# Two attentions with 16-wide heads: another order of SyncE's transfers, keys stacked ahead of queries, rows of ones by a transfer, mask work moved

## Chip, cores, metric

One core of one Trainium2 chip runs the whole program. The metric is device time in microseconds (us), median of the runs.

## What is computed

Four layers of attention and feed-forward on x [4, 512, 256] with a context of [4, 1024, 256]. The change touches the attentions of layer 1 and layer 2 only, which share one function:

```
L1 (q, k with biases)             L2 (mask_SxS2_bk0, no biases)
qh = LN(x) Wq^T + bq              q  = LN(x) Wq^T
kh = ctx Wk^T + bk                k  = ctx Wk^T
vh = ctx Wv^T + bv                v  = ctx Wv^T
scores = qh kh^T / 16             logits = where(mask, q k^T / 4, -1e9)
out = softmax(scores) vh          weights = softmax(logits), zero where masked
x = x + out Wo^T + bo             x = x + (weights v) Wo^T
```

Both have 16 heads of 16 columns, 512 queries and 1024 keys for each of 4 batches.

## The kernel before, in words

`head_attention` (from L911) is called for L1 and L2. A head has only 16 columns, so q and k are each split into three bf16 parts (`split`, L1007; hi, mid, lo), and six products of parts (`HEAD_TERMS`) are stacked along the 96 rows (`ROWS`) of `kst` and `qst`: one bf16 matmul over 96 rows gives scores of f32 precision. The split parts go to DRAM (`store`, L1029) and come back stacked (`stack`, L1051 for keys, L1053 for queries): 12 transfers for a group of four heads, six of 128 KB and six of 64 KB, each to 16 partitions. One split on GpSimd takes a cast of 1.04 us, a subtraction of 2.13 us, and both again.

The work is cut into `SLOTS` = 16 slots, slot s being batch b = s // 4 and head group g = s % 4, and each slot into 16 units. In unit w TensorE makes 128x1024 scores (L1240; in L2 the mask is added by a second matmul, L1243), ScalarE takes their exponential (L1307), and four products with V follow (L1255). Ahead of that, TensorE computes the scores of slot s + 1 the other way round (L1187) and VectorE takes the row maxima (L1373; L1370 in L2), 32 per slot. Their negatives are split in three (`negate`), transposed by TensorE (L1192), copied to `nT` (L1377), and written by three transfers (`negated`, L1060) to rows 96 to 98 of `qst`. Against them stand rows of ones in `kst`, so that the score matmul subtracts the maximum. TensorE's first score matmul of each slot waits for these three transfers.

After a slot, ScalarE empties the products into `osb`; SyncE takes the row sums (L1067), VectorE inverts them ("invert", L1360), and SyncE sends them to DRAM (L1069) and back as rows (L1074). The four steps are one function, `inverses`. GpSimd multiplies (`divided`, L1154 to L1159), and TensorE applies Wo ("y", L1226).

Three orders are written by hand. `first` is the work ahead of slot 0, `script` puts each later job (projections k and q, transposed rows xT, v, y, invert) at a unit, and SyncE's block lists its transfers one after another. SyncE stops at every wait, so what is behind a wait is issued later. For slot s SyncE does `inverses(s - 1)`, then the stores of the next batch's parts, then `stack(s + 3)`, then `negated(s + 1)`. Ahead of slot 0 it stores all three chunks of batch 0 (two of keys, one of queries), waits for all of them, stacks group 0, loads Wo, stacks groups 1 to 3, and only then comes to `negated(0)`.

GpSimd fills the rows of ones with a memset of 32 x 16384 (L1127) behind its first split. In L2 the mask is read and turned into bias tiles (VectorE L1420, L1421, L1424; TensorE L1266) ahead of the first projection, and the chunks share one buffer (`NB` = 1); L1 has two.

## Time and profile before

| what | us |
|---|---|
| median of 3 runs | 3467.8 (3457.25 to 3470.24) |
| profiled execution, its time | 3462.93 |
| its span | 3461.2 |
| L1 attention, in the span | 576 to 1206 |
| L2 attention, in the span | 1570 to 2286 |
| TensorE matmuls busy | 2923.6 (84%) |
| VectorE busy | 1542.2 (45%) |
| ScalarE busy | 1170.5 (34%) |
| GpSimd busy | 863.0 (25%) |

The stages follow one another with a barrier between, so a microsecond saved inside one attention is a microsecond of the whole. A busy share is a mean over stages with different limits; what an attention waits for is read in its own stretch.

### The profile page before, as it was taken

The page shows a single profiled execution, that of the slowest core. Times are in us where ns is not written, and L with a number is a line of the kernel's source. Part 1 is how long each engine was busy: PE and PEld are TensorE (multiplying, and loading weights), DVE is VectorE, ACT ScalarE, POOL GpSimd, SP SyncE. Part 2 cuts the span into 40 slices and gives each one's busy share as a digit, 9 for nine tenths or more (in the row PEclk, how much of TensorE's full clock was granted, in tenths as well). Part 3 has the DMA queues.
Part 4 walks back from the last instruction along what each step waited for, and adds up shares of the span by engine and source line. Part 5 has one row for each costly group of instructions (what it writes and reads, how often), then busy time and mean ns, then how long its engine had stood idle before and what let it go on. Part 6 is the DMA issues. An engine that isn't in the chain of part 4 may idle for free. (4 is left out here: it accounts for less than half of the span.)

```text
span 3461.2 us, 43464 instructions
## 1 busy us (share of the span) xinstructions
PE 2923.6 (84%) x15120; PEld 1706.6 (49%) x15172; DVE 1542.2 (45%) x3802; ACT 1170.5 (34%) x2231; POOL 863.0 (25%) x723
## 2 busy tenths in 40 slices
PE   6988887589888779993899999955979898978998
PEld 3444443123233269992233333334845555557997
DVE  2122236767667431115767667644155454432111
ACT  2121132144445523220244434531234343432332
POOL 0000002322120123333212120012345454533332
PEclk9999998699899979996799999966989999988998
DMA  3000000533333069983323332151220000017997
GB/s 106 0 0 0 0 7 29 78 50 54 52 59 47 22 216 325 315 249 91 54 41 57 50 59 33 20 205 59 31 82 3 4 1 1 1 45 258 322 324 220
DMA packets 225818, 309.00 MB, mean 89 GB/s; under 512 B 32881, under 2 KB 176139, under 8 KB 225611
## 3 DMA queue, kind: packets, MB, share of 16 engines
q1 hardware_dynamic: 205114, 272.79, 29.2%
q0 software_dynamic: 20496, 33.57, 4.2%
q8 instruction: 115, 1.88, 0.2%
q14 instruction: 93, 0.75, 0.1%
HBM read 258.97 MB, written 46.66 MB: 88 GB/s over the span
## 5 line engine op out<-in xcount | busy, mean ns | idle before, releaser
L1370 DVE CUSTOM_DVE_ANT_0 PS<-PS,L2a_biasq 128x512 f32<-128x512 f32 x512 | 346.4, 711 | 159.5 <-PE PS L1187 159.5
L1373 DVE TENSOR_REDUCE L1a_mx<-PS 128x1 f32<-128x512 f32 x512 | 328.1, 684 | 122.9 <-PE PS L1187 119.6
L1307 ACT ACTIVATE L2a_ex<-PS 128x1024 f32<-128x1024 f32 x256 | 261.4, 1025 | 325.0 <-PE PS L1243 314.9
L1307 ACT ACTIVATE L1a_ex<-PS 128x1024 f32<-128x1024 f32 x256 | 255.0, 1023 | 302.5 <-PE PS L1240 301.7
L3175 POOL TENSOR_SCALAR L3a_sm<-L3a_sm,L3a_rs 128x128 f32<-128x128 f32 (+3 forms) x256 | 273.3, 1089 | 241.7 <-DVE L3a_rs L3386 241.7
L1240 PE MATMUL PS<-L2a_qst,L2a_kst 99*128 99x512 bf16 x512 | 200.3, 391 | 28.8 <-DMA L2a_qst<-L2a_nT 25.8
L1187 PE MATMUL PS<-L1a_kst,L1a_qst 96*128 96x512 bf16 x512 | 192.6, 413 | 30.6 <-DMA L1a_qst<-L1a_q_parts 29.3
L1187 PE MATMUL PS<-L2a_kst,L2a_qst 96*128 96x512 bf16 x512 | 185.6, 403 | 30.3 <-DMA L2a_qst<-L2a_q_parts 28.0
L1240 PE MATMUL PS<-L1a_qst,L1a_kst 99*128 99x512 bf16 x512 | 161.2, 399 | 47.4 <-DMA L1a_qst<-L1a_nT 47.1
L1243 PE MATMUL PS<-L2a_biask,identb 128*128 128x512 bf16 x460 | 179.3, 390 | 0.0
L1913 ACT ACTIVATE L1f_hT<-PS,L1f_b 128x128 f32<-128x128 f32 x312 | 89.3, 368 | 221.7 <-PE PS L1871 221.7
L1913 ACT ACTIVATE L3f_hT<-PS,L3f_b 128x128 f32<-128x128 f32 x312 | 89.2, 369 | 188.9 <-PE PS L1871 188.9
L1187 PEld LDWEIGHTS PS<-L1a_kst,L1a_qst 96*128 96x128 bf16 x512 | 51.0, 100 | 206.7 <-DVE L1a_mx L1373 108.9
L1255 PE MATMUL PS<-L1a_ex,L1a_v 128*32 128x512 f32 x1024 | 144.1, 637 | 7.8 <-ACT L1a_osb L1294 7.2
L1871 PEld LDWEIGHTS PS<-L3f_xgT,L3f_w 128*128 128x128 f32 x1248 | 147.3, 194 | 3.9 <-DMA L3f_w<-in_L_ffn_expert_w_dram 2.0
L1871 PEld LDWEIGHTS PS<-L1f_xgT,L1f_w 128*128 128x128 f32 x1248 | 146.9, 194 | 4.3 <-DMA L1f_w<-in_L_ffn_w_dram 2.4
L1871 PE MATMUL PS<-L3f_xgT,L3f_w 128*128 128x128 f32 x1248 | 147.8, 277 | 1.4 <-DMA L3f_w<-in_L_ffn_expert_w_dram 1.4
L1871 PE MATMUL PS<-L1f_xgT,L1f_w 128*128 128x128 f32 x1248 | 147.5, 277 | 1.7 <-DMA L1f_w<-in_L_ffn_w_dram 1.7
L3301 ACT ACTIVATE L3a_sm<-L3a_sm,L3a_nmx 128x128 f32<-128x128 f32 (+3 forms) x256 | 141.0, 555 | 14.0 <-DVE L3a_nmx L3380 14.0
L1187 PEld LDWEIGHTS PS<-L2a_kst,L2a_qst 96*128 96x128 bf16 x512 | 50.6, 99 | 192.4 <-DVE L2a_mx L1370 86.2
L1881 PE MATMUL PS<-L3f_w,L3f_hT 128*128 128x256 f32 x624 | 141.0, 379 | 0.0
L1881 PE MATMUL PS<-L1f_w,L1f_hT 128*128 128x256 f32 x624 | 141.0, 379 | 0.0
(556 smaller groups left out, 4975.6 us busy)
## 6 DMA issues: line engine op xcount, KB each, us to landing
L1f_w<-in_L_ffn_w_dram SPq DMA_DIRECT2D x78, 1024.0 KB, 8.3
L3f_w<-in_L_ffn_expert_w_dram SPq DMA_DIRECT2D x78, 1024.0 KB, 7.8
L1a_kst<-L1a_k_parts SPq DMA_DIRECT2D x96, 128.0 KB, 5.2
L2a_kst<-L2a_k_parts SPq DMA_DIRECT2D x96, 128.0 KB, 5.1
L2f_w<-in_L_ffn_fc1s_dram SPq DMA_DIRECT2D x8, 1024.0 KB
L2f_w<-in_L_ffn_fc2s_dram SPq DMA_DIRECT2D x8, 1024.0 KB
L1a_k_parts<-L1a_parts SPq DMA_DIRECT2D x8, 768.0 KB, 4.0
L1a_qst<-L1a_q_parts SPq DMA_DIRECT2D x96, 64.0 KB, 5.4
```

The lines of the kernel that those rows point to most:

```text
L1187: mm = pe.matmul(o, qst[0:ROWS, h, q * P:(q + 1) * P], kst[0:ROWS, h, half * 512:(half + 1) * 512], start=True, stop=True)
L1240: mm = pe.matmul(scores[w % 2][:, kk, :], kst[0:ROWS + 3, h, kt * P:(kt + 1) * P], qst[0:ROWS + 3, h, :], start=True, stop=not masked)
L1243: mm = pe.matmul(scores[w % 2][:, kk, :], identb[:], biask[:, kt, :], start=False, stop=True)
L1255: mm = pe.matmul(O[32 * j:32 * j + CW, :], v[:, g, kt, j, :], ex[:, (4 * u + j) % NE, kk * 512:(kk + 1) * 512], start=(kt == 0), stop=(kt ...
L1307: act.activation(ex[:, n % NE, :], scores[w % 2], ACT.Exp, scale=scale).then_inc(s_exp, 1)
L1370: ins = dve.tensor_tensor_reduce(o, o, biasq[:, q, half * 512:(half + 1) * 512], 1.0, -3e38, ALU.add, ALU.max, mx[:, q, h, half:half + 1])
L1373: ins = dve.reduce_max(mx[:, q, h, half:half + 1], o, AX.X)
L1871: mm = pe.matmul(PS[:, H_BANK[j % 2][m // 4], (m % 4) * P:(m % 4 + 1) * P], w1[:, j % SETS, k, m * P:(m + 1) * P], xgT[:, j % 2, k * P:(k ...
L1881: mm = pe.matmul(PS[:, Y_BANK[j % 2], 0:D], hT[:, j % 2, k, :], w2[:, j % SETS, k, :], start=(k == 0), stop=(k == FT - 1))
L1913: ins = act.activation(hT[:, j % 2, m, :], PS[:, H_BANK[j % 2][m // 4], (m % 4) * P:(m % 4 + 1) * P], M["act_fn"], bias=b1f[:, ds(e * FT + ...
L3175: pool.tensor_scalar(p, p, rs[:, i % 3, u, q:q + 1], None, ALU.mult).then_inc(pn_s, 1)
L3301: act.activation(p, p, ACT.Exp, bias=nmx[:, i % 3, u, q:q + 1], scale=SCALE, accum_out=su[:, i % 3, u, q:q + 1]).then_inc(exp_s, 1)
```

## The change

- SyncE ahead of slot 0: the first key chunk is stored and group 0's keys are stacked at once; then the second key chunk, the rows of ones, the query chunk, group 0's queries, group 1, Wo, `negated(0)`, and groups 2 and 3.
- The rows of ones come by one transfer of 3 x 16 x 1024 bf16 from a tile of ones (`row1`, a memset of 128 x 1024 ahead of GpSimd's first split). The memset of 32 x 16384 is gone.
- SyncE in slot s: `inverses` is cut into `take_sums` and `bring_inverses`. `stack_keys` and `stack_queries` for slot s + 3 come first, except in the second slot of a batch (g = 1), where both stores come first and the stacking stands between the two halves of `inverses`. `negated` stays last.
- `script`: the q projections at units 11 and 12 instead of 14 and 15, y one unit later, invert one unit earlier.
- L2: the mask work of TensorE and VectorE moves from ahead of the first projections to the job "stats", behind batch 0's projections. Key chunk 1 of batch 0 gets a buffer of its own inside `ex`, which is free then; later chunks still share one.

```diff
-    NB = 1 if masked else 2
+    USES = [n if n < 2 else 0 if masked else n % 2 for n in range(3 * B)]
...
-        script += [(start + 4 + f, 2, ("xT", b, f)) for f in range(DT)] + [(start + 14 + m, 2, ("q", b, m)) for m in range(DT)]
+        script += [(start + 4 + f, 2, ("xT", b, f)) for f in range(DT)] + [(start + 11 + m, 2, ("q", b, m)) for m in range(DT)]
...
-            script.append((UNITS * G * (b + 1) + (12 + q if b < B - 1 else 7), 2, ("y", b, q)))
+            script.append((UNITS * G * (b + 1) + (13 + q if b < B - 1 else 7), 2, ("y", b, q)))
...
-        script.append((UNITS * (s + 1) + (8 if s < SLOTS - 1 else 4), 2, ("invert", s)))
+        script.append((UNITS * (s + 1) + (7 if s < SLOTS - 1 else 4), 2, ("invert", s)))
...
+        kf = sb(c, pre + "kf", [P, 1 if masked else 2, SK]); parts = sb(c, pre + "parts", [P, 1 if masked else 2, 3, SK], BF16)
+        row1 = sb(c, pre + "row1", [P, SK], BF16)
...
+        whole = [(kf[:, 0, :], parts[:, 0, :, :]),
+                 (ex[:, 2, :], ex[:, 4:6, :].rearrange("p e n -> p (e n)").bitcast(BF16)[:, 0:3 * SK].rearrange("p (i n) -> p i n", i=3)) if masked
+                 else (kf[:, 1, :], parts[:, 1, :, :])]
...
+        def user_before(chunk):
+            return max([n for n in range(chunk) if USES[n] == USES[chunk]], default=None)
+
+        def wait_stored(eng, chunk):
+            eng.wait_ge(stored[chunk % 2], 16 * (chunk // 2 + 1))
...
         def split(eng, chunk, chain):
-            buf = chunk % NB
             V.wait_done(eng, 0, at[chunk_jobs(chunk)[1]])
-            if chunk >= NB:
-                eng.wait_ge(stored[(chunk - NB) % 2], 16 * ((chunk - NB) // 2 + 1))
-            f, hi, mid, lo = kf[:, buf, :], parts[:, buf, 0, :], parts[:, buf, 1, :], parts[:, buf, 2, :]
+            if user_before(chunk) is not None:
+                wait_stored(eng, user_before(chunk))
+            f, three = buffers(chunk)
+            hi, mid, lo = three[:, 0, :], three[:, 1, :], three[:, 2, :]
...
-                def all_stored(b):
-                    for n in range(2):
-                        done = sum(chunk % 2 == n for chunk in range(3 * b + 3))
-                        sp.wait_ge(stored[n], 16 * done)
-
-                def stack(s):
+                def stack_keys(s):
                     b, g = s // G, s % G
+                    wait_stored(sp, 3 * b + g // 2)
                     if b:
                         sp.wait_ge(s_full, UNITS * (s - G + 1))
                     for r, (i, j) in enumerate(TERMS):
-                        k0, q0 = b * 3 * D + j * D + g * 4 * HD, b * 3 * D + i * D + g * 4 * HD
+                        k0 = b * 3 * D + j * D + g * 4 * HD
                         sp.dma_start(kst[HD * r:HD * (r + 1), 4 * g:4 * g + 4, :],
                                      kdram[k0:k0 + 4 * HD, :].rearrange("(h d) n -> d h n", d=HD)).then_inc(stacked[g], 16)
+
+                def stack_queries(s):
+                    b, g = s // G, s % G
+                    wait_stored(sp, 3 * b + 2)
+                    if b:
+                        sp.wait_ge(s_full, UNITS * (s - G + 1))
+                    for r, (i, j) in enumerate(TERMS):
+                        q0 = b * 3 * D + i * D + g * 4 * HD
                         sp.dma_start(qst[HD * r:HD * (r + 1), 4 * g:4 * g + 4, :],
...
-                def inverses(s):
-                    e = s % 2
-                    row = 0 if e else HD
+                def take_sums(s):
+                    e, row = s % 2, 0 if s % 2 else HD
                     sp.wait_ge(o_free, s + 1)
                     for j in range(4):
                         sp.dma_start(sums[32 * j:32 * j + 32, e, :], osb[32 * j + row:32 * j + row + 1, e, :]).then_inc(sums_in, 16)
+
+                def bring_inverses(s):
+                    e = s % 2
                     sp.wait_ge(inv_s, s + 1)
                     sp.dma_start(rdram[e].rearrange("j (a n) -> (j a) n", a=32), inv[:, e, :]).then_inc(inv_out, 16)
...
-                for n in range(3):
-                    store(n)
-                all_stored(0)
-                stack(0)
+                store(0)
+                stack_keys(0)
+                store(1)
+                sp.wait_ge(zeroed, 3)
+                sp.dma_start(kst[ROWS:ROWS + 3, :, :], row1[0:3, None, :].broadcast_to([3, H, SK])).then_inc(ones_in, 16)
+                store(2)
+                stack_queries(0)
+                stack_keys(1)
+                stack_queries(1)
...
                 for dst, src in wo_loads:
                     sp.dma_start(dst, src).then_inc(wo_in, 16)
-                for s in range(1, G):
-                    stack(s)
                 negated(0)
-                sp.wait_ge(zeroed, 2)
+                for s in range(2, G):
+                    stack_keys(s)
+                    stack_queries(s)
                 for s in range(SLOTS - 1):
                     b, g = s // G, s % G
+                    if g != 1 and s and s + G - 1 < SLOTS:
+                        stack_keys(s + G - 1)
+                        stack_queries(s + G - 1)
                     if g == 1 and b + 1 < B:
                         store(3 * (b + 1) + 1)
+                        store(3 * (b + 1) + 2)
                     if s:
-                        inverses(s - 1)
+                        take_sums(s - 1)
                     if g == 0 and b + 1 < B:
                         store(3 * (b + 1))
                     if g == 1 and b + 1 < B:
-                        store(3 * (b + 1) + 2)
-                        all_stored(b + 1)
-                    if 1 <= s and s + G - 1 < SLOTS:
-                        stack(s + G - 1)
+                        stack_keys(s + G - 1)
+                        stack_queries(s + G - 1)
+                    if s:
+                        bring_inverses(s - 1)
                     negated(s + 1)
                 for s in range(SLOTS - 2, SLOTS):
-                    inverses(s)
+                    take_sums(s)
+                    bring_inverses(s)
...
                 pool.memset(rb[:], 0.0).then_inc(zeroed, 1)
+                pool.memset(row1[:], 1.0).then_inc(zeroed, 1)
+                pool.wait_ge(zeroed, 3)
                 split(pool, 1, chain)
-                pool.memset(kst[ROWS:P, :, :], 1.0).then_inc(made, 1)
-                pool.wait_ge(made, G + 1)
...
                     if w == 0:
-                        pe.wait_ge(made, G + 1)
+                        pe.wait_ge(ones_in, 16)
...
-                if masked:
-
-                    for kt in range(KT):
-                        pe.wait_ge(mk_s, 2 if kt < 4 else kt - 1)
...
-                    pe.wait_ge(mk_s, 2 + KT)
                 for j in first:
+                    if j[0] == "stats" and masked:
+                        pe.wait_ge(mk_s, 2)
+                        for kt in range(KT):
+                            if kt >= 4:
+                                pe.wait_ge(mk_s, kt - 1)
...
+                        pe.wait_ge(mk_s, 2 + KT)
                     if j[0] not in only_dve:
                         fill(j)
...
                     if j[0] == "stats":
+                        if masked:
+                            dve.wait_ge(mask_in, 16)
+                            dve.tensor_scalar(biasq[:], mraw[:], BIG, -BIG, ALU.mult, ALU.add).then_inc(mk_s, 1)
+                            dve.tensor_reduce(any_[:], mraw[:], AX.X, ALU.max).then_inc(mk_s, 1)
+                            for kt in range(KT):
+                                dve.wait_ge(mk_full, kt + 1)
+                                dve.tensor_copy(biask[:, kt, :], PS[:, 4 + kt % 4, :].bitcast(BF16)[:, 0:S]).then_inc(mk_s, 1)
+                            dve.wait_ge(mk_s, 2 + KT)
                         stats(1)
...
-                        if part == 0 and chunk >= NB:
-                            dve.wait_ge(*parts_of(chunk - NB))
-                        dst = kf[:, chunk % NB, part * 512:(part + 1) * 512]
+                        if part == 0 and user_before(chunk) is not None:
+                            dve.wait_ge(*parts_of(user_before(chunk)))
+                        dst = buffers(chunk)[0][:, part * 512:(part + 1) * 512]
...
@@ -1415,14 +1453,6 @@
                 stats(0)
                 for k in range(QT):
                     dve.tensor_scalar(xn[:, k, :], X[:, k, :], mv[:, k, 0:1], rstd[:, k:k + 1], ALU.subtract, ALU.mult).then_inc(xn0_s, 1)
-                if masked:
-                    dve.wait_ge(mask_in, 16)
-                    dve.tensor_scalar(biasq[:], mraw[:], BIG, -BIG, ALU.mult, ALU.add).then_inc(mk_s, 1)
```

Where the instructions now stand, at three places. First SyncE's queue of L1 ahead of slot 0 (transfers with their tiles; `k_parts` and `q_parts` are the split parts in DRAM). Before, with the pairs of stack transfers repeating behind:

```order
L1038 DMA L1a_k_parts<-L1a_parts 128x3x1024 x2
L1038 DMA L1a_q_parts<-L1a_parts 128x6x512
L1051 DMA L1a_kst<-L1a_k_parts 16x4x1024
L1053 DMA L1a_qst<-L1a_q_parts 16x4x512
L1051 DMA L1a_kst<-L1a_k_parts 16x4x1024
```

and now:

```order
L1051 DMA L1a_k_parts<-L1a_parts 128x3x1024
L1060 DMA L1a_kst<-L1a_k_parts 16x4x1024 x6
L1051 DMA L1a_k_parts<-L1a_parts 128x3x1024
L1109 DMA L1a_kst<-L1a_row1 3x16x1024
L1051 DMA L1a_q_parts<-L1a_parts 128x6x512
L1070 DMA L1a_qst<-L1a_q_parts 16x4x512 x6
L1060 DMA L1a_kst<-L1a_k_parts 16x4x1024 x6
L1070 DMA L1a_qst<-L1a_q_parts 16x4x512 x6
L1115 DMA L1a_bo<-in_L1_xattn_bo_dram 128x256
L1117 DMA L1a_wo<-in_L1_xattn_Wo_dram 16x2x256 x8
L1077 DMA L1a_qst<-L1a_nT 1x4x512 x3
L1060 DMA L1a_kst<-L1a_k_parts 16x4x1024 x6
```

Six key transfers now go out before the query parts are split, and the first negated maxima stand ahead of 24 stack transfers instead of behind them. Second, SyncE's queue in slot 1 of L1 (g = 1), from the sums to the negated maxima. Before, with the other ten stack transfers left out:

```order
L1067 DMA L1a_sums<-L1a_osb 32x1x16 x4
L1069 DMA L1a_inverses<-L1a_inv 128x16
L1074 DMA L1a_rb<-L1a_inverses 16x512 x4
L1038 DMA L1a_q_parts<-L1a_parts 128x6x512
L1051 DMA L1a_kst<-L1a_k_parts 16x4x1024
L1053 DMA L1a_qst<-L1a_q_parts 16x4x512
...
L1060 DMA L1a_qst<-L1a_nT 1x4x512 x3
```

and now, with slot 2 (g = 2) behind it:

```order
L1051 DMA L1a_q_parts<-L1a_parts 128x6x512
L1083 DMA L1a_sums<-L1a_osb 32x1x16 x4
L1060 DMA L1a_kst<-L1a_k_parts 16x4x1024 x6
L1070 DMA L1a_qst<-L1a_q_parts 16x4x512 x6
L1088 DMA L1a_inverses<-L1a_inv 128x16
L1093 DMA L1a_rb<-L1a_inverses 16x512 x4
L1077 DMA L1a_qst<-L1a_nT 1x4x512 x3
L1060 DMA L1a_kst<-L1a_k_parts 16x4x1024 x6
L1070 DMA L1a_qst<-L1a_q_parts 16x4x512 x6
L1083 DMA L1a_sums<-L1a_osb 32x1x16 x4
```

The 12 stack transfers no longer stand directly ahead of the negated maxima. Third, VectorE at the start of L2 (biasq, any and biask are the mask's tiles, kf a projected chunk). Before:

```order
L1333 RECIPROCAL L2a_rstd<-L2a_std 128x4
L1417 TENSOR_SCALAR L2a_xn<-X,L2a_mv,L2a_rstd 128x256 x4
L1420 TENSOR_SCALAR L2a_biasq<-L2a_ex 128x4096
L1421 TENSOR_REDUCE L2a_any<-L2a_ex 128x4
L1424 COPY L2a_biask<-PS 128x512 x8
L1390 COPY L2a_kf<-PS 128x512 x2
```

and now, at the end of batch 0's projections:

```order
L1030 CAST L2a_parts<-L2a_kf 128x1024
L1032 TENSOR_TENSOR L2a_parts<-L2a_kf,L2a_parts 128x1024
L1442 COPY L2a_v<-PS 128x16x16 x4
L1378 TENSOR_SCALAR L2a_biasq<-L2a_ex 128x4096
L1379 TENSOR_REDUCE L2a_any<-L2a_ex 128x4
L1382 COPY L2a_biask<-PS 128x512 x8
L1354 BN_STATS L2a_st<-X 128x6 x12
```

The mask's ten instructions of VectorE stand behind the split of the queries and ahead of the statistics of batches 1 to 3.

## Rows read from the trace of the kernel before

**Rows 1.** Waits of TensorE, whole span: waiter and releaser, us in total, times, longest us.

```profile
PE PS L1240 <- DMA L1a_qst<-L1a_nT: 47.1, 10, 7.6
...
PE PS L1226 <- POOL L1a_aT L1159: 14.9, 3, 11.9
```

**Rows 2.** Waits of TensorE, L2 attention from its first scores on.

```profile
PE PS L1240 <- DMA L2a_qst<-L2a_nT: 20.5, 9, 5.9
```

**Rows 3.** Timeline, start of L1: start us, us, engine, line, operation, tiles, count.

```profile
576.19 0.40 SPq L1077 DMA_DIRECT2D L1a_wk<-in_L_xattn_Wk_dram  x1
...
588.39 0.69 DVE L1017 CAST L1a_parts<-L1a_kf 128x1024 bf16<-128x1024 f32 x1
...
598.47 14.18 POOL L1127 MEMSET L1a_kst<- 32x16384 bf16 x1
...
600.26 12.95 DVE L1017 CAST L1a_parts<-L1a_kf 128x1024 bf16<-128x1024 f32 x1
...
614.49 0.36 SPq L1038 DMA_DIRECT2D L1a_q_parts<-L1a_parts  x1
...
629.65 18.80 PE L1187 MATMUL PS<-L1a_kst,L1a_qst 96*128 96x512 bf16 x32 [29.28 <-DMA L1a_qst<-L1a_q_parts]
...
651.84 1.99 SPq L1060 DMA_DIRECT2D L1a_qst<-L1a_nT  x3
...
658.47 1.01 PE L1240 MATMUL PS<-L1a_qst,L1a_kst 99*128 99x512 bf16 x2 [7.11 <-DMA L1a_qst<-L1a_nT]
```

**Rows 4.** Windows, L1: busy of PE, PEld, DVE, ACT, POOL; PEclk, DMA share, GB/s.

```profile
654.00:656.00 2.00, 0.00 (x0) 0.00 (x0) 0.00 (x0) 0.00 (x0) 0.00 (x0) 0.50 1.04 131
```

**Rows 5.** Timeline, start of L2, all engines.

```profile
1570.30 0.38 SPq L1077 DMA_DIRECT2D L2a_wk<-in_L_xattn_Wk_dram  x1
...
1576.54 2.29 DVE L1420 TENSOR_SCALAR L2a_biasq<-L2a_ex 128x4096 bf16<-128x4096 uint8 x1 [1.52 <-DMA L2a_ex<-in_mask_SxS_bk_dram]
...
1587.33 9.21 PE L1199 MATMUL PS<-ctxT,L2a_wk 128*128 128x512 f32 x16 [0.52 <-DVE L2a_biask L1424]
...
1625.63 0.36 SPq L1038 DMA_DIRECT2D L2a_q_parts<-L2a_parts  x1
...
1632.36 0.23 DVE L1333 RECIPROCAL L2a_rstd<-L2a_std 128x12 f32<-128x12 f32 x1 [0.44 <-ACT L2a_std L1299]
...
1641.22 0.70 DVE L1370 CUSTOM_DVE_ANT_0 PS<-PS,L2a_biasq 128x512 f32<-128x512 f32 x1 [8.63 <-PE PS L1187]
```

**Rows 6.** Timeline, L1, slot 5 (g = 1) and start of slot 6.

```profile
853.99 2.48 SPq L1067 DMA_DIRECT2D L1a_sums<-L1a_osb  x4
...
860.13 0.24 DVE L1360 RECIPROCAL L1a_inv<-L1a_sums 128x16 f32<-128x16 f32 x1
...
865.23 0.40 DVE L1377 COPY L1a_nT<-PS 12x512 bf16<-12x512 bf16 x1
...
872.89 1.93 SPq L1060 DMA_DIRECT2D L1a_qst<-L1a_nT  x3
...
879.02 1.03 PE L1240 MATMUL PS<-L1a_qst,L1a_kst 99*128 99x512 bf16 x2 [6.49 <-DMA L1a_qst<-L1a_nT]
```

**Rows 7.** Timeline, L1, TensorE: negated maxima at unit 11 of five slots, and a stall.

```profile
864.17 0.39 PE L1192 MATMUL PS<-identb,L1a_nsp 128*12 128x128 bf16 x4 [0.26 <-DVE L1a_mx L1373]
...
899.86 0.39 PE L1192 MATMUL PS<-identb,L1a_nsp 128*12 128x128 bf16 x4 [0.26 <-DVE L1a_mx L1373]
...
911.93 0.72 PE L1240 MATMUL PS<-L1a_qst,L1a_kst 99*128 99x512 bf16 x2 [3.71 <-DMA L1a_qst<-L1a_nT]
...
931.58 0.39 PE L1192 MATMUL PS<-identb,L1a_nsp 128*12 128x128 bf16 x4 [0.26 <-DVE L1a_mx L1373]
...
1136.29 0.39 PE L1192 MATMUL PS<-identb,L1a_nsp 128*12 128x128 bf16 x4 [0.26 <-DVE L1a_mx L1373]
...
1161.98 0.33 PE L1192 MATMUL PS<-identb,L1a_nsp 128*12 128x128 bf16 x3 [1.50 <-DVE L1a_nsp L1342]
```

**Rows 8.** Timeline, L2, GpSimd: start of a split in slot 4.

```profile
1861.22 1.04 POOL L1013 CAST L2a_parts<-L2a_kf 128x1024 bf16<-128x1024 f32 x1 [0.29 <-DMA L2a_k_parts<-L2a_parts]
```

22 lines of the change are left out of this document (9 added, 13 removed).

## The prediction

> **What bounds the kernel now.** I read the waits of TensorE first, because both attentions are chains of short matmuls and the question is who ends its idle time. In L1 the longest waits are for three small transfers, the negated maxima: 47.1 us in ten waits [rows 1]. The first, 7.1 us, is the one ahead of slot 0 [rows 3]. The other nine add up to 40.0 us, and stand at starts of slots 2 and later. In L2 the same nine come to 20.5 us [rows 2]. The maxima are ready long before: VectorE copies them at 865.23, SyncE issues them at 872.89, and TensorE goes on at 879.02 after 6.49 us of idle [rows 6]. In between SyncE sends the stack of slot 8.
>
> Then I read the timeline of the start of L1, top to bottom [rows 3]. The layer begins at 576.19 and its first matmul on stacked data runs at 629.65, after 29.28 us of idle. Two things lie in this. A cast of VectorE takes 12.95 us (600.26 to 613.21), where the same cast took 0.69 us at 588.39. GpSimd's memset of the rows of ones runs from 598.47 to 612.65, and the cast ends 0.6 us behind it. The query store at 614.49 waits for the cast. Then all 12 transfers of group 0, 1.18 MB, have to pass: the engines are full (share 1.04) at 131 GB/s [rows 4], so these take 9.0 us of the 15.2 us from the store to the matmul. The stretch of rows 4 is also the end of the backlog of groups 1 to 3, behind which the first maxima, issued at 651.84, land only at 658.4. L2 starts in the same way, but its mask work stands ahead of its first projection: from 1576.54 to 1587.33, 10.8 us [rows 5].
>
> **Start of L1.** The memset goes, so the cast costs 0.69 us and the query store moves from 614.49 to 602.2. The key transfers of group 0 pass while VectorE still splits the queries, so behind the store only 0.39 MB of queries remain: 3.0 us in place of 9.0. The other 6.2 us (the store itself, issue and landing) stay. The rows of ones go by a transfer that the trace doesn't show. It is 98 KB to three partitions, between two stores. If it spreads like the stack it takes 0.8 us; if three of 16 engines carry it at 131/16 = 8.2 GB/s each, it stands for 4.0 us in their queues ahead of the query store. I take 1 us, near the lower end, since part of it passes while the queries are still being split; the bounds are 0 and 4. The first matmul is then at 602.2 + 6.2 + 3.0 + 1 = 612.4, 17.2 us earlier. VectorE is free by 602.2 + 7.0 = 609.2 (7.0 us from query store to the end of the statistics, [rows 5]), so it doesn't take over as the wait. The 32 maxima stay as they are, VectorE's pace. The first negated maxima then meet empty queues. They took 6.6 us; nothing shows them unloaded, so the bounds are 0 and the 4.6 us that lie behind their issue, and I take a gain of 2.5. Together 20 us.
>
> The Trainium skill, DMA: Bandwidth & Descriptors, section Rules for kernel authors, says that an outermost dimension below 16 confines a transfer to that many engines, which speaks against ones in three rows. By that rule alone the sum would end 3 us later, at 3332.
>
> **Start of L2.** Without the mask ahead of it the order is that of L1: query store at 1570.30 + (602.2 - 576.19) = 1596.3. Stacked queries are there 10.2 us later, at 1606.5. VectorE is now the later one: 7.0 us of V and statistics and the mask's 10.8 us, both in place behind the split, end at 1614.1. First maximum then, against 1641.22 [rows 5]: 27.1 us. The private buffer of key chunk 1 is what allows the L1 order; its two units of work are hidden behind VectorE's. For the first negated maxima I take 1 us. Together 28 us. So of the mask's 10.8 us only the part up to 1606.5 is hidden, 7.6 us are on the path, and they are in this sum.
>
> **Slots.** Where g is 2, 3 or 0, the stack goes out at the slot's start and its 9.0 us of data are through when the maxima come at unit 11, so these stalls go. Where g = 1, the stack goes behind the sums. With the sums issued by 856.5 [rows 6] it would be through at about 867 (1.5 us of lag, an estimate). The inverses then take two hops behind it, put at 3 us (before, the hops, a store, its landing and 12 issues fill the 12.8 us from 860.13 to 872.89), the maxima 1.93 us of issue and about 2 us of landing: 874, where TensorE is ready at 872.5. So a stall of about 1 us stays for 6.5 in three slots of L1. L2's slots are longer and should keep none.
>
> A stall costs more than its length. Between two negations at unit 11 the distance was 25.69 us without a stall (1136.29 to 1161.98), 35.69 with the 6.49 us stall, and 31.72 with one of 3.71 us [rows 7]. The surplus is 3.5 and 2.3 us: behind a stall TensorE starts at half the granted clock, as the 0.50 of an idle engine shows [rows 4]. Three large and six small stalls in L1 make 24 us of surplus, 0.6 of their length; L2 at that ratio gives 12. The bounds are 0 (the slots differ in other ways) and these.
>
> The later y and the earlier inverses should take 2 of the 3.0 us that TensorE waits for the divided sums in mid-layer (14.9 less 11.9, the end of the layer, where the order stays the same) [rows 1]. The q projections at units 11 and 12 make the parts ready before slot 1, 5 or 9 begins, so SyncE's two stores at the head of these slots delay nothing. Costs: the 1 us three times in L1; VectorE may stand at the earlier reciprocal (3.7 us from the last sum's issue to 860.13, less one unit of 1.6 us, leaves about 2 for the landing), for which I take 3 us over both layers, bounds 0 and 15; and in L2 q's first copy needs the shared buffer, which GpSimd still splits from 1861.22 for 6.6 us [rows 8], for which I take 2 us, bounds 0 and 7. That is 8 us.
>
> **Sum.** 20 + 28 + 40 + 24 + 20.5 + 12 + 2 - 8 = 138.5. From the profiled execution's own 3462.93 that is 3324; it stands 4.9 us below the median of the runs, so I forecast 3329 us. All other stages stay. What a measurement of this kernel can tell from no change is about 0.5%, 17 us.
>
> **Rivals.** *The stalls with g = 1 stay*, because the inverses, behind 1.18 MB of stack, hold SyncE until the slot ends. For it: my margin there is negative already. Against: 5 us of it are gained in any case by not standing directly behind the stack. Price: in L1 three of about 7 us with 3.5 of surplus each, 31; in L2 three of up to 5.9 with surplus, up to 28, less the 3 counted: 3329 + 56 = 3385. Chance 0.10.
>
> *The surplus isn't the clock's* and doesn't come back: 36 us, 3365. For it: the one slot without a stall, 13, also has no stack transfers beside it. Against: the surplus is larger behind the larger stall. Chance 0.06.
>
> *The cast is slow for another reason* than the memset: 12.3 us remain in L1, and about as much in L2: 3354. Against: the cast ends 0.6 us behind the memset. Chance 0.04. The Trainium skill, SBUF — State Buffer, section Who interferes with whom, has VectorE's cast and GpSimd block each other for a whole instruction; by that rule this rival falls and 3329 stands, and the trace agrees with 12.95 us against 0.69.
>
> *The order doesn't matter*, as the transfers fill the engines anyway (1.04) and what leads now is late then: only L2's start remains partly, 3450 to 3470. Against: from 658 on the queues run empty between stacks. Chance 0.03.
>
> *VectorE stops at the reciprocal* (slower). In the slots that stack first, 24 of them, the sums queue behind the stack. VectorE works in order, so all maxima behind the reciprocal wait, and TensorE has three banks, some 2 us of cover. With the 2 us left for the landing, sums that are 11 us late (9.0 of data and 2 of lag) cost 7 each, 170 in all: 3499. It decides against the change from 9.8 us late. Against: the stack goes out at the slot's start, units ahead of the sums. Chance 0.02. The remaining 0.03 is for gains half as large by several small misses, some 3395.
>
> **How the numbers follow.** Forecast 3329 with chance 0.72. Its own range is 3308 (no costs, both starts at their better bounds, and the 4.9 us between profile and median) to 3352 (costs and starts at their worse bounds). The range is 3308 to 3385, which takes in the first three rivals. Faster by over 0.5% 0.95 (forecast, the first three rivals and the remainder), same 0.03, slower 0.02.
>
> **What the profile will show.** Right: L1's first stacked matmul 36 us after the layer's first transfer, not 53.5; no cast over 2 us while the layer starts; L2's first maximum 44 us after its first transfer, not 71; TensorE's waits for negated maxima under 10 us in both layers together, apart from slot 0; the distance of negations in L1 near 26 us in every slot without projections. Wrong: reciprocals that wait for sums, waits of 5 us or more in slots 2, 6 and 10, half clock inside the slots without a wait ahead of it, or a wait of VectorE's copies for GpSimd's split in L2.

## The result and the profile after

| what | before | changed |
|---|---|---|
| median of the runs, us | 3466.13 (3457.25 to 3470.24, 4 runs) | 3349.59 (3343.09 to 3351.55, 4 runs) |
| ratio | | 0.9664, 95% interval 0.964 to 0.9688 |
| span of the profiled execution | 3461.2 | 3341.4 |
| mean granted clock | 0.913 | 0.925 |

The change gains 116.5 us in the medians and 119.8 in the spans, where the prediction's sum has 138.5. The time lies in the range, 20.6 us above the forecast. The stretches between landmarks tell where it went:

| stretch | before | changed | gain | forecast |
|---|---|---|---|---|
| L1, first transfer to first score matmul | 82.28 | 61.83 | 20.5 | 20 |
| L1, first score matmul to last negated maxima | 503.5 | 442.8 | 60.7 | 61.5 |
| L2, first transfer to first score matmul | 98.98 | 69.85 | 29.1 | 28 |
| L2, first score matmul to last negated maxima | 564.7 | 553.2 | 11.6 | 29 |

(The forecast column adds the terms of the prediction that lie in the stretch: 40 + 24 + 2 less 4.5 of costs; 20.5 + 12 less 3.5. The 3 us for VectorE at the reciprocal are halved between the layers.) The four gains add up to 121.9 us; the rest of the program gave back 2.1. Three stretches came as worked out. One didn't: **L2's slots**. A second profile of the same kernel has 444.4 and 549.9 us for the two slot stretches, so differences under some 3 us between single profiles tell nothing there.

The waits of TensorE, whole span (engine, line, what it waited for: us in total, times, longest):

```profile
PE PS L1221 <- DVE L2a_mx L1408: 18.2, 14, 3.0
PE PS L1216 <- DMA L1a_qst<-L1a_q_parts: 12.4, 1, 12.4
PE PS L1255 <- POOL L1a_aT L1188: 11.9, 1, 11.9
PE PS L1221 <- DVE L1a_mx L1411: 9.1, 14, 3.0
PE PS L1221 <- DVE L2a_nsp L1372: 5.5, 2, 3.0
PE PS L1269 <- DMA L2a_qst<-L2a_nT: 3.7, 1, 3.7
PE PS L1269 <- DMA L1a_qst<-L1a_nT: 3.7, 1, 3.7
```

Two rows of the same view of the kernel before:

```profile
PE PS L1240 <- DMA L2a_qst<-L2a_nT: 25.8, 10, 5.9
PE PS L1192 <- DVE L2a_mx L1370: 7.3, 14, 2.4
```

With [rows 1], the waits for negated maxima fell from 47.1 and 25.8 us to 3.7 and 3.7, and what is left stands ahead of slot 0. What grew is the first row: in L2 the transposes of the negated maxima wait for VectorE (the row names the running maximum that stands directly behind the negating chain) 14 times, 18.2 us, where the same 14 waits were 7.3 us before.

The start of L1, timelines of SyncE, VectorE and TensorE (start us, us, engine, line, operation; in brackets the idle time before and who ended it), against [rows 3]:

```profile
574.90 0.40 SPq L1096 DMA_DIRECT2D L1a_wk<-in_L_xattn_Wk_dram  x1
592.64 2.68 SPq L1060 DMA_DIRECT2D L1a_kst<-L1a_k_parts  x6
596.26 1.41 DVE L1026 CAST L1a_parts<-L1a_kf 128x1024 bf16<-128x1024 f32 x1
597.57 0.93 SPq L1109 DMA_DIRECT2D L1a_kst<-L1a_row  x1
600.95 0.38 SPq L1051 DMA_DIRECT2D L1a_q_parts<-L1a_parts  x1
606.46 2.66 SPq L1070 DMA_DIRECT2D L1a_qst<-L1a_q_parts  x6
611.36 18.80 PE L1216 MATMUL PS<-L1a_kst,L1a_qst 96*128 96x512 bf16 x32 [12.35 <-DMA L1a_qst<-L1a_q_parts]
633.55 1.94 SPq L1077 DMA_DIRECT2D L1a_qst<-L1a_nT  x3
636.73 1.01 PE L1269 MATMUL PS<-L1a_qst,L1a_kst 99*128 99x512 bf16 x2 [3.66 <-DMA L1a_qst<-L1a_nT]
```

No cast is above 1.41 us, the first stacked matmul comes 36.5 us after the first transfer (53.5 before), and the negated maxima need 3.2 us from issue to the score matmul instead of 6.6. The start of L2, VectorE and TensorE, against [rows 5]:

```profile
1514.13 1.42 DVE L1442 COPY L2a_v<-PS 128x256 f32<-128x256 f32 x4
1515.47 2.28 DVE L1378 TENSOR_SCALAR L2a_biasq<-L2a_ex 128x4096 bf16<-128x4096 uint8 x1
1517.67 4.41 DVE L1379 TENSOR_REDUCE L2a_any<-L2a_ex 128x4 f32<-128x4096 uint8 x1
1522.78 3.33 DVE L1382 COPY L2a_biask<-PS 128x512 bf16<-128x512 bf16 x8 [0.70 <-PE PS L1297]
1531.99 0.70 DVE L1408 CUSTOM_DVE_ANT_0 PS<-PS,L2a_biasq 128x512 f32<-128x512 f32 x1 [0.22 <-DVE L2a_rstd L1363]
1558.36 0.58 PE L1269 MATMUL PS<-L2a_qst,L2a_kst 99*128 99x512 bf16 x1 [3.68 <-DMA L2a_qst<-L2a_nT]
```

VectorE stands almost nowhere: V, the mask, the statistics and the first maximum follow one another, 43.5 us after the layer's first transfer at 1488.51 (70.9 before).

Now the slot of L2 that holds the first kind of new wait, VectorE (the chain that negates and splits the maxima), GpSimd (the division) and TensorE:

```profile
1660.33 0.25 DVE L1398 RECIPROCAL L2a_inv<-L2a_sums 128x16 f32<-128x16 f32 x1
1665.31 0.18 DVE L1368 TENSOR_REDUCE L2a_nm<-L2a_mx 128x16 f32<-128x32 f32 x1
1665.53 1.03 DVE L1369 TENSOR_TENSOR L2a_nsp<-L2a_nm 128x16 bf16<-128x16 f32 x1
1666.59 0.17 DVE L1370 TENSOR_TENSOR L2a_nr<-L2a_nm,L2a_nsp 128x16 f32<-128x16 f32 x1
1666.80 1.12 DVE L1371 TENSOR_TENSOR L2a_nsp<-L2a_nr 128x16 bf16<-128x16 f32 x1
1667.96 0.20 DVE L1372 TENSOR_TENSOR L2a_nsp<-L2a_nr,L2a_nsp 128x16 bf16<-128x16 f32 x1
...
1665.25 1.28 POOL L1185 TENSOR_TENSOR L2a_rb<-L2a_osb,L2a_rb 128x512 f32<-128x512 f32 x1 [25.84 <-DMA L2a_rb<-L2a_inverses]
1666.60 1.29 POOL L1188 TENSOR_TENSOR L2a_aT<-L2a_aT,L2a_rb 128x512 f32<-128x512 f32 x1
1667.88 4.83 POOL L1174 TENSOR_SCALAR L2a_xn<-X,L2a_mv,L2a_rstd 128x256 f32<-128x256 f32 x4
...
1668.93 0.59 PE L1221 MATMUL PS<-identb,L2a_nsp 128*12 128x128 bf16 x4 [1.98 <-DVE L2a_mx L1408]
```

```profile
1665.00:1667.00 2.00, 1.95 (x12) 0.35 (x10) 1.86 (x6) 1.19 (x2) 1.67 (x2) 1.00 0.00 0
1667.00:1669.00 2.00, 0.07 (x1) 0.07 (x2) 1.97 (x5) 0.00 (x0) 2.00 (x2) 0.95 0.00 0
1669.00:1671.00 2.00, 2.00 (x8) 0.83 (x9) 1.44 (x5) 0.00 (x0) 2.00 (x3) 0.50 0.00 0
1671.00:1673.00 2.00, 2.00 (x8) 0.75 (x6) 1.03 (x3) 1.02 (x1) 1.71 (x2) 0.70 0.01 4
```

Before the change the same chain was through just ahead of GpSimd (VectorE and GpSimd of the kernel before):

```profile
1818.73 0.17 DVE L1339 TENSOR_TENSOR L2a_nsp<-L2a_nm 128x16 bf16<-128x16 f32 x1
1819.15 0.18 DVE L1341 TENSOR_TENSOR L2a_nsp<-L2a_nr 128x16 bf16<-128x16 f32 x1
1819.36 0.18 DVE L1342 TENSOR_TENSOR L2a_nsp<-L2a_nr,L2a_nsp 128x16 bf16<-128x16 f32 x1
1820.15 1.26 POOL L1154 TENSOR_TENSOR L2a_aT<-L2a_osb,L2a_rb 128x512 f32<-128x512 f32 x1 [25.43 <-DMA L2a_rb<-L2a_inverses]
```

0.6 us lay between them. (In two of L2's slots the two met already, from 1859.08 and 2014.11 on.) The change brings the division forward by one unit, some 2 us in L2, and with that onto the chain: 18 of the chain's 64 operations in L2 take over 0.3 us, where 6 did before. The Trainium skill, SBUF — State Buffer, section Who interferes with whom, says that a VectorE instruction with both inputs in SBUF contends with a GpSimd instruction that reads SBUF, and that the one that is first keeps the port for its whole length. The ends within 0.03 us and the 0.17 us of the one that was first agree. Not every GpSimd instruction that reads SBUF held them, though: beside its TENSOR_SCALAR from 1667.88 on, the fourth operation took 0.20 us, and with the division yet earlier two took 0.26 and 0.17 us (from 1667.02 and 1667.31 on) in the midst of the same one. There the measurement decides: here it is GpSimd's two-input operations and its casts that hold them.

### The profile page after: what moved, and what is told of

Its sections match the earlier page's. It is cut to its first block and busy times, and to the rows that moved or that the text cites. A ratio compares the mean times of both kernels' runs of the same rounds, so it can differ in the third digit from the quotient of the medians.

```text
span 3341.4 us, 43557 instructions
## 1 busy us (share of the span) xinstructions
PE 2907.0 (87%) x15172; PEld 1706.8 (51%) x15172; DVE 1531.9 (46%) x3802; ACT 1170.1 (35%) x2231; POOL 837.2 (25%) x723
## 5 line engine op out<-in xcount | busy, mean ns | idle before, releaser
L1269 PE MATMUL PS<-L2a_qst,L2a_kst 99*128 99x512 bf16 x512 | 199.6, 390 | 3.7 <-DMA L2a_qst<-L2a_nT 3.7
L1272 PE MATMUL PS<-L2a_biask,identb 128*128 128x512 bf16 x512 | 198.5, 388 | 0.0
L1216 PE MATMUL PS<-L1a_kst,L1a_qst 96*128 96x512 bf16 x512 | 185.5, 399 | 13.5 <-DMA L1a_qst<-L1a_q_parts 12.4
L1216 PE MATMUL PS<-L2a_kst,L2a_qst 96*128 96x512 bf16 x512 | 183.7, 400 | 8.2 <-DVE L2a_mx L1408 6.1
L1269 PE MATMUL PS<-L1a_qst,L1a_kst 99*128 99x512 bf16 x512 | 153.5, 383 | 3.9 <-DMA L1a_qst<-L1a_nT 3.7
L1284 PE MATMUL PS<-L1a_ex,L1a_v 128*32 128x512 f32 x1024 | 136.2, 604 | 7.8 <-ACT L1a_osb L1324 7.2
L1216 PEld LDWEIGHTS PS<-L1a_kst,L1a_qst 96*128 96x128 bf16 x512 | 49.6, 97 | 177.1 <-DVE L1a_mx L1411 109.2
L1284 PE MATMUL PS<-L2a_ex,L2a_v 128*32 128x512 f32 x1024 | 136.3, 605 | 1.6 <-ACT L2a_osb L1324 0.7
```

Source lines behind the costliest of these rows:

```text
L1216: mm = pe.matmul(o, qst[0:ROWS, h, q * P:(q + 1) * P], kst[0:ROWS, h, half * 512:(half + 1) * 512], start=True, stop=True)
L1269: mm = pe.matmul(scores[w % 2][:, kk, :], kst[0:ROWS + 3, h, kt * P:(kt + 1) * P], qst[0:ROWS + 3, h, :], start=True, stop=not masked)
L1272: mm = pe.matmul(scores[w % 2][:, kk, :], identb[:], biask[:, kt, :], start=False, stop=True)
L1284: mm = pe.matmul(O[32 * j:32 * j + CW, :], v[:, g, kt, j, :], ex[:, (4 * u + j) % NE, kk * 512:(kk + 1) * 512], start=(kt == 0), stop=(kt ...
```

## The experiments

Theory: that overlap is what L2's slots lost, some 15 to 20 us. Rivals: L2's slots are bound by something else; the early reciprocal or the early transfers of SyncE cost it. Further runs take the other steps of the prediction apart. All ratios are to the kernel before on the same chip. "Slots" below is the stretch from the first score matmul to the last negated maxima.

**The change again**, as the yardstick, no edit:

> The changed kernel once more, as the yardstick for the others of this call: 3345 to 3352 us, ratio 0.966, and in L2 again some 14 short waits of TensorE for the running maxima (2 to 3 us each, 18 us in all).

3342.8 us, ratio 0.9654 (0.9633 to 0.9675), 2 us under the expected 3345 to 3352, and 17.5 us of that wait in 14 times, as expected.

**Division one unit later, in L2 alone.**

```
-        script.append((UNITS * (s + 1) + (7 if s < SLOTS - 1 else 4), 2, ("invert", s)))
+        script.append((UNITS * (s + 1) + ((8 if masked else 7) if s < SLOTS - 1 else 4), 2, ("invert", s)))
```

> The change, but in L2 the division of the sums stays one unit later, as before the change. Theory: one unit earlier, GpSimd's two tensor operations of the division run exactly while VectorE negates and splits the maxima, two of VectorE's short operations take 1.03 and 1.12 us instead of 0.17, TensorE waits 2 to 3 us in 13 slots and runs on for 4 us at half the granted clock. Then these waits fall from 18.2 to under 8 us, VectorE's negating chain holds no operation over 0.3 us in L2, and the time falls by 15 to 25 us against the change, to about 3329. Rival: what L2's slots give is set by something else (VectorE's own pace, the softmax), the waits move elsewhere, and the time stays within 3 us of the change.

3323.2 us, ratio 0.9598 (0.9576 to 0.9621), 19.6 us below the change run beside it. L2's slots take 538.4 us instead of 553.2 (549.9 in the change's second profile). The chain (timelines of VectorE and GpSimd of this kernel):

```profile
1669.30 0.17 DVE L1369 TENSOR_TENSOR L2a_nsp<-L2a_nm 128x16 bf16<-128x16 f32 x1
1669.71 0.17 DVE L1371 TENSOR_TENSOR L2a_nsp<-L2a_nr 128x16 bf16<-128x16 f32 x1
1671.52 1.26 POOL L1185 TENSOR_TENSOR L2a_rb<-L2a_osb,L2a_rb 128x512 f32<-128x512 f32 x1 [27.81 <-DMA L2a_rb<-L2a_inverses]
```

TensorE's wait for the running maxima is 8.6 us in 14 times (under 8 expected), 9.6 less, and the stretch is 14.8 shorter: the rest is mostly the half clock behind the waits. In the window from 1669 on the clock stood at 0.50 above; here (same columns) it is 1.00:

```profile
1669.00:1671.00 2.00, 1.82 (x13) 0.36 (x12) 1.83 (x9) 1.02 (x1) 0.00 (x0) 1.00 0.31 66
```

The expected chain without an operation over 0.3 us didn't come: eight are left, beside GpSimd's splits and in two slots its division. Two negations of slots without projections stood 34.11 and 34.71 us from the one before with the overlap, 32.32 and 32.32 without: 4.2 us for 2.7 us of added wait. The rival of another bound fell.

**The same in both layers** (`8 if s < SLOTS - 1 else 4`).

> The same in both layers. Theory: in L1 the division one unit earlier costs little (one wait of 2.97 us in the whole layer), so this is within 3 us of the kernel with the later division in L2 alone. Rival: in L1 the inverses then come too late behind the stack in slots 2, 6 and 10, and waits for negated maxima of 2 us or more return there, 5 to 10 us in all.

3324.0 us, ratio 0.9593 (0.9571 to 0.9614). L1's slots take 441.6 us (442.8 with the change), and no wait for negated maxima comes back in either layer. So with the new order of SyncE the early division is of no use in L1 and harm in L2.

**Division early, but GpSimd waits for VectorE's chain.** Reciprocal and transfers stay where the change has them.

```
                     pool.wait_ge(rb_s, 64 * (s + 1))
+                    if masked and s + 2 < SLOTS:
+                        pool.wait_ge(nr_s, s + 3)
```

> The change with one wait more: in L2 GpSimd's two tensor operations of the division wait until VectorE has split the next negated maxima. VectorE's reciprocal and SyncE's transfers stay one unit early, as in the change. Theory (the two engines' overlap costs it): no operation of the negating chain over 0.3 us, TensorE's waits for running maxima from 18.2 to under 8 us, and the time within 3 us of the kernel with the later division, 3325. Rival (the early reciprocal or the early transfers cost it): 3345 as with the change.

3337.4 us, ratio 0.963 (0.9611 to 0.965): under half of the expected gain over the change's 0.9654, and the 3325 missed. L2's slots take 546.7 us, 6.5 less than with the change. But the mechanism shows cleanly (timelines of VectorE, GpSimd and TensorE of this kernel):

```profile
1669.01 0.17 DVE L1371 TENSOR_TENSOR L2a_nsp<-L2a_nm 128x16 bf16<-128x16 f32 x1
1669.43 0.18 DVE L1373 TENSOR_TENSOR L2a_nsp<-L2a_nr 128x16 bf16<-128x16 f32 x1
1669.96 1.26 POOL L1187 TENSOR_TENSOR L2a_rb<-L2a_osb,L2a_rb 128x512 f32<-128x512 f32 x1 [25.88 <-DVE L2a_nsp L1374]
1670.61 0.39 PE L1223 MATMUL PS<-identb,L2a_nsp 128*12 128x128 bf16 x4 [0.18 <-DVE L2a_mx L1410]
1752.19 3.78 PE L1242 MATMUL PS<-L2a_xT,L2a_wq 128*128 128x512 f32 x4 [5.37 <-DVE L2a_kf L1430]
```

The wait for the running maxima is 4.7 us in 14 times, and two operations of the chain in L2 are left over 0.3 us. The slots of L2 between projections are at 32.32 us again, with reciprocal and transfers still early, so they weren't the cause. What was given back lies elsewhere: behind the division GpSimd splits a key chunk, into the one shared buffer. Starting that 1.5 us later than with the late division (1744.79 against 1743.30) made TensorE wait 5.37 us for the q projection's copy, where it waits 0.48 with the late division. Two slots grew to 48.45 and 47.11 us from 41.76 in both. A further 8.8 us between the spans of this run and the late division's lie behind L2's attention (1180.0 against 1171.2 us), which the edit doesn't touch.

**Division yet one unit earlier in L2** (`(6 if masked else 7)`).

> The change with the division in L2 yet one unit earlier. Theory of the overlap: GpSimd's two operations are then through before VectorE's chain starts, beside VectorE's maxima, which read PSUM and were not slowed in the other kernels; so the chain is at 0.2 us again and most of the 20 us come, 3325 to 3332, with perhaps 1 us per slot of VectorE waiting for the sums at the reciprocal. Rival (earlier is worse as such, because VectorE stands at the reciprocal): slower than the change, 3355 or more.

3328.7 us, ratio 0.9612 (0.9593 to 0.9631), L2's slots 538.0. The overlap is mostly avoided on the other side. Not in all slots: ten operations of the chain are over 0.3 us, and TensorE's wait is still 11.5 us. In one slot VectorE's first operation still took 0.97 us (1665.78, beside GpSimd's at 1665.45) and TensorE waited 1.08. In the same slot VectorE waited 0.28 us for the sums at the reciprocal at 1659.02. Earlier as such is not worse; only the coincidence is. L2's slots take 549.9 to 554.1 us in the four profiles of kernels with the change's division and order there (the change twice, and the two last runs below), and 538.0 to 539.0 in the four with the new order and the division at another unit.

**Old order of SyncE in the slots**, all else of the change kept.

```
-                    if g != 1 and s and s + G - 1 < SLOTS:
-                        stack_keys(s + G - 1)
-                        stack_queries(s + G - 1)
...
                     if s:
                         take_sums(s - 1)
+                        bring_inverses(s - 1)
...
+                    if s and s + G - 1 < SLOTS:
                         stack_keys(s + G - 1)
                         stack_queries(s + G - 1)
-                    if s:
-                        bring_inverses(s - 1)
```

> The change with SyncE's order inside the slots as before (sums, inverses, then the stack, then the negated maxima); the starts of both layers, the ones and the units of invert, q and y stay changed. Theory: the waits for negated maxima come back, 30 to 40 us in nine waits of L1 and 15 to 25 us in L2, each followed by a stretch at half clock: 60 to 70 us slower than the change, about 3412 (0.985). Rival, that the surplus is not the clock's: only the waits' own length comes back, 45 us, 3394. Rival, that the starts made the gain: under 10 us.

3368.6 us, ratio 0.9708 (0.9681 to 0.9735): 15 to 19 us above the change, not 60 to 70. L1's slots lose 22.2 us, L2's 1.3, which is within the scatter. The waits for negated maxima come back only to 11.7 us in L1 and 2.5 in L2, slot 0 apart. The order and the units thus cover for one another.

**New order of SyncE in the slots alone**, on the kernel before (division at 8, y at 12, q at 14, old starts).

```
+                    if g != 1 and s and s + G - 1 < SLOTS:
+                        stack(s + G - 1)
...
                         all_stored(b + 1)
-                    if 1 <= s and s + G - 1 < SLOTS:
                         stack(s + G - 1)
+                    if s:
+                        bring_inverses(s - 1)
```

> The kernel before with only SyncE's new order inside the slots (stack ahead of sums and inverses, behind the sums where g is 1), division still at unit 8, y at unit 12, old starts. Theory: the waits for negated maxima outside slot 0 fall from 40 and 20 us to under 6 together, L1's slots gain 55 to 60 and L2's about 25, because the division stays one unit later: 80 to 85 us faster than before, about 3383 (0.976). Rival, that the earlier division is needed for it: the inverses come too late and the gain is under 60.

3395.2 us, ratio 0.9782 (0.9754 to 0.9811), 12 us short of the expected 3383. L1's slots gain 49.3 us, where 55 to 60 were expected, and L2's 25.7. The starts lose 1.2 and 3.5 us. The waits outside slot 0 are 5.5 us in L1, all three at the slots behind g = 1, and none in L2. That L2 keeps its 25.7 us here and 11.6 in the change is the overlap once more. This one edit carries more than half of the whole gain.

**The three numbers of the script alone**, on the kernel before (q at 11, y from 13, division at 7).

> The kernel before with only the three numbers of the script changed (q at units 11 and 12, y from 13, division at 7). Theory, from the kernel with the old order and the new units, where the waits for negated maxima in the slots were 14 us against 60: L1's slots gain 35 to 40 us, L2's about 10, the starts nothing: 3415 to 3420 (0.987). Rival: the units help only with the new starts and buffers, as L2's single buffer makes the earlier q wait for GpSimd's split: under 25 us, 3445.

3454.6 us, ratio 0.9969 (0.9954 to 0.9984): the rival's "under 25 us", not my 45. L1's slots gain 15.2 us, L2's 2.5, and L2 has the overlap's waits, 18.9 us. The rival's reason, L2's single buffer, doesn't carry this, as L1 with its two buffers fell short by 20 us and more. I had read their worth off the run with SyncE's old order, which also stacks six keys and then six queries instead of turns, and doesn't hold the keys back for the queries' store (issued 0.5 us behind it at 703.47, against 3.8 us at 725.79 here). In the same slot of both, from the issue of the inverses, the negated maxima were issued 8.8 us later, but the score matmul came at 14.0 us with keys first and at 15.3 in turns. That order seems to be worth 1.3 us a stack; no run isolates it, so what makes up the 23 us between the two kernels' L1 slots stays open.

**Old order of SyncE and old unit of the division together.**

> The change with SyncE's old order in the slots, and the division at its old unit in both layers; q and y stay at their new units. Theory: with the old order SyncE reaches the stack one unit (1.6 us) later than with the early division, so L1's waits for negated maxima rise from 11.7 us to 20 to 30 and L2's from 2.5 to 8 to 12, while the overlap's 15 us in L2 go away: 3370, about the time of the kernel with the old order alone. Rival: the q projections at unit 11 did all of it, and the waits stay at 12 us: 3352.

3372.3 us, ratio 0.9731 (0.971 to 0.975). The waits for negated maxima in L1 rise from 11.7 to 25.5 us, in L2 from 2.5 to 9.4. So under the old order the early division does pay: 13.3 us in L1's slots (478.3 against 465.0), and in L2, where its overlap comes with it, 3.8 (558.3 against 554.5). In the medians, whose intervals overlap, 3.7 us of it show; the spans differ by 4.4. Of the rest, 5.4 us lie behind L2's attention (1178.8 against 1173.4 us), which neither edit touches and which took 1171.2 to 1183.3 us in the fourteen profiles of this case; 2.6 lie between L2's last negation and the layer's end (53.3 against 50.7), where the overlap of the last slot went away too.

**Ones by transfer alone**, on the kernel before.

```
-                pool.memset(kst[ROWS:P, :, :], 1.0).then_inc(made, 1)
+                pool.memset(row1[:], 1.0).then_inc(zeroed, 1)
...
+                sp.dma_start(kst[ROWS:ROWS + 3, :, :], row1[0:3, None, :].broadcast_to([3, H, SK])).then_inc(ones_in, 16)
```

> The kernel before, with only the 14 us memset of the rows of ones replaced by a memset of one row and a transfer; order of transfers and of the mask unchanged. Theory: the casts of VectorE beside it fall from 12.95 and 10.77 us to under 1.5, and each layer's first stacked matmul comes 10 to 12 us earlier: 3442 to 3447 us, 21 us less than before (0.994). Rival: the cast is slow for another reason and stays above 10 us; no change of time. Second rival: the query store, now earlier, meets the transfers of the ones and of the keys, and half of it is lost: 3455.

3441.9 us, ratio 0.9946 (0.9926 to 0.9966). TensorE and VectorE of this kernel:

```profile
597.18 1.41 DVE L1014 CAST L1a_parts<-L1a_kf 128x1024 bf16<-128x1024 f32 x1
619.25 18.79 PE L1190 MATMUL PS<-L1a_kst,L1a_qst 96*128 96x512 bf16 x32 [19.32 <-DMA L1a_qst<-L1a_q_parts]
1601.02 0.69 DVE L1014 CAST L2a_parts<-L2a_kf 128x1024 bf16<-128x1024 f32 x1 [2.20 <-DMA L2a_k_parts<-L2a_parts]
```

The casts fall from 12.95 and 10.77 us, and, counted from the layer's first transfer, L1's first stacked matmul comes 10.1 us earlier and L2's first maximum 9.1 us earlier. The rival of another cause for the slow cast fell.

**First negated maxima behind the stacks of groups 2 and 3**, as before the change.

```
-                negated(0)
                 for s in range(2, G):
...
+                negated(0)
```

> The change, but SyncE issues the first negated maxima behind the stacks of groups 2 and 3, as before. Theory: SyncE's 24 further issues take 11 us and are over when the maxima come, and only the data of these two stacks, 18 us, may still hold them: 2 to 4 us later in each layer, 3353 to 3358. Rival: the order costs nothing, as the stacks are through in any case (3349). Second rival: the whole data lie ahead of them, 8 us in each layer (3365).

3347.3 us, ratio 0.9656 (0.9629 to 0.9683). The time can't tell it from the change, but the wait can: 6.62 us ahead of slot 0 in L1 instead of 3.66, and 3.67 instead of 3.68 in L2. The likely reason is that in L2 the mask work gives the stacks time to pass.

**Mask work of L2 back ahead of the first projections.**

```
+                if masked:
+                    for kt in range(KT):
+                        pe.wait_ge(mk_s, 2 if kt < 4 else kt - 1)
...
                 for j in first:
-                    if j[0] == "stats" and masked:
```

> The change with the mask work of L2 back ahead of the first projections, on TensorE and VectorE. Theory: of its 10.8 us only the part hidden behind the query's transfer is lost: L2's first maximum 7 to 8 us later than with the change (51 us after the layer's first transfer), 3357. Rival: nothing is hidden by the new place, and the time is that of the change, 3349; or all of it, 3360.

3355.4 us, ratio 0.9675 (0.965 to 0.9701). L2's first maximum stands 48.8 us after the layer's first transfer (1541.24 less 1492.43) instead of 43.5: 5.3 us, where I expected 7 to 8. The new place hides half of the mask's work.

## Why the prediction was right, and where it missed

- **What bounds**: right. The waits for negated maxima outside slot 0 were real, and went to none. The 3.0 us of waits for divided sums in mid-layer went too (14.9 to 11.9), 2 forecast.
- **Start of L1**: 20.5 for 20. The first stacked matmul came 17.0 us earlier (17.2 forecast), the first negated maxima gained 3.4 (2.5). Of this the ones alone are 10.1 and the place of the first negated maxima 3.0. The rest, about 7, fits the keys that pass while the queries are split; it has no run of its own. The ones' transfer cost more than the 1 us taken: the query store needed 5.5 us to its landing (600.95 to 606.46), against 3.7 in the kernel before's L2 (1625.63 to 1629.31). It was 5.6 us in the run with the ones alone (601.87 to 607.45), where no stack goes ahead of it, and 3.7 in that run's L2, where the ones went out 7 us before it. A window of that run between the ones' issue and the query store's data (columns as above) shows the ones by themselves:

```profile
601.30:602.30 1.00, 0.00 (x0) 0.00 (x0) 0.96 (x3) 0.00 (x0) 0.00 (x0) 1.00 0.18 25
```

  A share of 0.18 at 25 GB/s is three of 16 engines at 8.2 GB/s each, the case of the 4 us bound. Part of these passed before the store came; 1.8 us were left of them.
- **Start of L2**: 29.1 for 28. VectorE became the later one, as said. Of the 27.4 us at the first maximum, the mask's new place is only 5.3 and the ones are about 9. The other 13, from keys ahead of queries and the chunk's own buffer, have no run of their own.
- **L1's slots**: 60.7 us for 61.5, the 40 us of waits and 20.7 more. The surplus behind a wait came back, but its size was off. The prediction's 3.5 and 2.3 us rest on a distance of 25.69 us in a slot without stack transfers; from 26.21 us, the distance in seven slots of the changed kernel, it was 3.0 behind 6.49 us and 1.8 behind 3.71 [rows 7]. With SyncE's old order it was 1.8 behind 2.51 and behind 2.08, but 0.2 behind 2.09 and behind 0.64. So it isn't 0.6 of the wait but some 2 to 3 us where it comes at all, and the wait's length alone doesn't decide that.
- **The stalls with g = 1**: the feared 1 us didn't come. SyncE of the changed kernel:

```profile
824.69 1.70 SPq L1093 DMA_DIRECT2D L1a_rb<-L1a_inverses  x4
826.44 1.94 SPq L1077 DMA_DIRECT2D L1a_qst<-L1a_nT  x3
```

  The stack does hold the inverses: their first hop, issued at 820.04, landed at 824.69, 4.65 us where the free path takes 1.43. That is 10.5 us behind the sums' last issue, just where the sum had the end of the stack. From there the prediction put 3 us for both hops, but SyncE waits only for the first: the second is four issues, and the maxima went out 1.75 us later.
- **The step that failed: "L2 at that ratio gives 12" and the costs of 8 beside it.** L2's slots gave 11.6 us of about 29. The prediction priced the early division only at VectorE's reciprocal, as a wait for the sums, and the earlier inverses even as part of a gain of 2. It never asked what GpSimd, started 2 us earlier, would run beside. The runs put 11.5 to 14.8 us of L2's slots on that (549.9 and 553.2 to 538.4 us when the division goes back by one unit), and 1 to 3 more at the layer's end (51.3 and 53.3 to 50.3); the medians differ by 19.6, and what is left of that isn't located. Late and yet earlier division both recover it, and GpSimd held back without moving the rest clears the chain. The remaining 2 to 3 us are surplus and costs: L2 without the overlap gained 26.4, of which 20.5 were waits, so the surplus net of costs was 6, not 8.5. The Trainium skill, SBUF — State Buffer, has the rule on two SBUF inputs in the very section, Who interferes with whom, that the prediction cites for the cast; the prediction drew on the one and not on the other.
- **Rivals**: all fell. VectorE stood for the sums only at the end of the layer, in the last two slots, as before. The price of that rival was also miscounted: 18 slots stack first, nine a layer, and not 24, so 126 us and not 170, which changes nothing in the forecast. The list of what would prove the forecast wrong held none of what did cost the time.
- **What the run of one part alone shows against the reasoning by parts**: the forecast sum took each wait once and gave it to the order. The new order alone removes 34.6 of L1's 40 us and all of L2's. All the rest of the change, with the old order, removes 28.4 of 40 and 17.9 of 20.5. In either order of making them, the second has little left to do; the sum was right because it counted each wait once.

The best version found is the change with the division left at unit 8, in L2 or in both layers: 3323.2 and 3324.0 us, against 3342.8 for the change and 3465.3 for the kernel before, measured beside them.

## What to carry to other kernels

Before an off-path engine is made earlier, lay its new interval over what the other engines do at that moment, and look there for short operations that read SBUF twice: here one of 0.17 us became 1.1 and stood in front of the whole pipeline. Count a removed wait once, and try the parts singly: here one order of transfers carried over half of the gain and one of the three small moves made beside it cost some 12 to 20 us. A wait behind a different engine's work can be cured by moving that work either way, but not by holding it back if its own successor is late next.

## What was not expected of the hardware

- VectorE operations of 0.17 us, with both inputs in SBUF, took 1.03, 1.12 and up to 1.99 us beside GpSimd's two-input operations of 1.26 to 2.15 us, and 0.17 to 0.26 us beside its TENSOR_SCALAR; the maxima, which read PSUM and in L2 one SBUF tensor, kept 0.69 to 0.73 us beside the same GpSimd operations.
- A wait of TensorE of 1.98 us was followed by a granted clock of 0.50 and 0.70 in the next two windows of 2 us. In the kernel with the late division the same windows show 1.00.
- Six transfers of keys and then six of queries seemed to be through 1.3 us sooner than the same twelve in turns.
